# One load of the first layer's wq and wk in place of two, in a two-layer graph attention kernel

**Profile.** One profiled execution on the slowest core, in us unless ns is written; L12 is line 12 of the kernel. 1 busy time (PEld: TensorE's weight loads), 2 busy tenths in 40 slices (PEclk: granted clock), 3 DMA queues, 4 the chain that ended last, 5 costly groups with the idle time before them and its releaser, 6 DMA issues.

```text
span 84.5 us, 2026 instructions; the slowest of 8 cores (82.7 to 84.5 us)
## 1 busy us (share of the span) xinstructions
PE 73.8 (87%) x654; PEld 61.8 (73%) x654; DVE 65.3 (77%) x273; ACT 51.1 (61%) x196; POOL 44.3 (52%) x73
## 2 busy tenths in 40 slices
PE   4889799899998999799999999999999999969000
PEld 1174689699985997599899999978786898645000
DVE  1000175849699997999998999989989998897980
ACT  6000703740945464589999999999999972920200
POOL 4000540030380337640072996799997699984850
PEclk9999999999999999999999999999999999999955
DMA  2889989910000000000000000000000010051013
GB/s 29 223 152 309 315 288 336 291 69 5 8 0 0 0 4 0 4 8 0 0 0 0 8 0 4 0 8 4 0 4 0 8 62 0 0 186 61 1 62 124
DMA packets 3470, 5.43 MB, mean 64 GB/s; under 512 B 386, under 2 KB 1540, under 8 KB 3460
## 3 DMA queue, kind: packets, MB, share of 16 engines
q1 hardware_dynamic: 3460, 5.31, 21.1%
HBM read 4.26 MB, written 1.05 MB: 63 GB/s over the span
## 4 chain that ended last, share of the span: by engine, by line
PE 58%; DVE 12%; DMA 12%; issue 6%; SPq 3%; ACT 3%; POOL 1%; POOLq 1%; DVEq 0%
PE bank L701 25%; DMA xT_sb<-xT 12%; PE bank L890 9%; PE bank L861 9%; PE bank L875 5%; PE bank L853 4%; DVE act L573 3%; PE bank L887 3%; PE bank L802 2%; DVE stats L563 2%; PE bank L813 1%; DVE act L555 1%; SPq L239 1%; DVE v L641 1%; DVE act L649 1%
## 5 line engine op out<-in xcount | busy, mean ns | idle before, releaser
L451 ACT ACTIVATE prob<-bank,nmax 128x128 f32<-128x128 f32 x64 | 23.3, 449 | 0.5 <-DVE nmax L607 0.5
L451 ACT ACTIVATION_READ_ACCUMULATOR prob<-bank,nmax 128x1 f32 x64 | 17.6, 289 | 0.0
L358 POOL TENSOR_TENSOR prob<-prob,rinv 128x512 f32<-128x512 f32 x15 | 15.7, 1061 | 3.4 <-DVE rinv L614 3.3
L607 DVE CUSTOM_DVE_ANT_0 bank<-bank,mask_sb 128x128 f32<-128x128 f32 x64 | 16.2, 323 | 0.0
L327 POOL TENSOR_TENSOR rstd<-mean_var,mhalf_c 128x2 f32<-128x2 f32 x4 | 2.8, 694 | 12.4 <-DVE mean_var L569 12.4
L890 PE MATMUL bank<-wproj_sb,v 128*128 128x256 f32 x32 | 9.0, 405 | 0.0
L458 ACT COPY prob<-bank 128x512 f32<-128x512 f32 x14 | 8.2, 683 | 1.3 <-PE bank L861 1.2
L607 DVE DVE_READ_ACCUMULATOR2_ANT nmax<- 128x1 f32 x64 | 9.0, 140 | 0.0
L861 PE MATMUL bank<-ident,prob 128*128 128x128 f32 x64 | 8.3, 275 | 0.0
L322 POOL TENSOR_TENSOR rnorm<-ssq,mhalf_c 128x2 f32<-128x2 f32 x4 | 2.9, 719 | 9.4 <-ACT bank L428 9.4
L861 PEld LDWEIGHTS bank<-ident,prob 128*128 128x128 f32 x64 | 7.2, 141 | 0.8 <-issue 0.2
(11 more groups left out here) (106 smaller groups left out, 189.0 us busy)
## 6 DMA issues: line engine op xcount, KB each, us to landing
xT_sb<-xT SPq DMA_DIRECT2D x4, 256.0 KB, 8.2
act<-x SPq DMA_DIRECT2D x4, 256.0 KB, 10.2
out<-act SPq DMA_DIRECT2D x8, 128.0 KB, 1.7
wqk_sb<-wqk SPq DMA_DIRECT2D x2, 256.0 KB, 3.9
wqk_sb<-wqk SPq DMA_DIRECT2D x1, 512.0 KB, 11.0
wv0T_sb<-wv0T SPq DMA_DIRECT2D x1, 256.0 KB, 5.8
wv1w_sb<-wv1w SPq DMA_DIRECT2D x1, 256.0 KB, 10.8
vectors_sb<-vectors SPq DMA_DIRECT2D x1, 256.0 KB, 10.8
```

The costliest lines, as they stand in the source:

```text
L358: nc.gpsimd.tensor_tensor(prob[p][:, r], prob[p][:, r], rinv[p][:, r].unsqueeze(2).to_broadcast([N, J, N]), ALU.mult).then_inc(softmax_ste ...
L451: last = nc.scalar.activation(prob[p][:, r, j], bank[score_bank[p][r]][:, j * N:(j + 1) * N], ACT.Exp, bias=nmax[p][:, r, j:j + 1], scale= ...
L607: last = nc.vector.tensor_tensor_reduce(out=score, in0=score, in1=mask_sb[:], scale=-SCALE, scalar=LARGEST, op0=ALU.add, op1=ALU.min, accu ...
```

**Starting point.**

| what | before |
|---|---|
| time, median of 3 runs (lowest to highest) | 85.89 us (85.58 to 88.29) |
| profiled execution: its time, its span on the slowest core (5) | 86.6 us, 84.5 us |
| spans of cores 0 to 7 | 83.1, 83.4, 84.0, 83.1, 83.3, 84.5, 82.7, 83.4 us |
| median of one M product on cores 0 to 7 | 380, 634, 631, 380, 634, 634, 383, 380 ns |
| busy on core 5: TensorE, VectorE, ScalarE, GpSimd | 87%, 77%, 61%, 52% of the span |
| transfers on core 5 | 5.43 MB in 3470 packets |

**Computes.**

```python
def _L0_gnn_ref(neuron_states, adjacency, Wq, Wk, Wv):
    q = jnp.einsum('bnd,ed->bne', neuron_states, Wq)
    k = jnp.einsum('bnd,ed->bne', neuron_states, Wk)
    v = jnp.einsum('bnd,ed->bne', neuron_states, Wv)
    rel = jnp.einsum('bnd,bmd->bnm', q, k)
    rel = adjacency.T[None, :, :] * rel
    rel = rel / jnp.linalg.norm(rel, axis=2, keepdims=True)
    return jnp.einsum('bnm,bmd->bnd', rel, v)
...
x = _layernorm(x + _L0_gnn_ref(x, adj, Wq, Wk, Wv), axis=-1)
x = _layernorm(x + _L1_gnn_ref(x, w_qkv, w_proj, b_proj, ln_gamma, ln_beta, adj), axis=-1)
```

**Modification.** M's two chunks of weights lie in HBM as two blocks, `wqk0[e]`, each with 128 rows of 2 KB (wq and wk of one feature). The host now puts both chunks of a partition side by side, and one transfer with 128 rows of 4 KB loads them; it has one semaphore, on which the first chunk's products wait.

```diff
-        wqk0_loaded = sems("wqk0_loaded", C)
+        wqk0_loaded = sem("wqk0_loaded")
...
-            def load_wqk0(e):
-                sp.dma_start(wqk0_sb[:, e], wqk0[e]).then_inc(wqk0_loaded[e], DMA)
+            def load_wqk0():
+                sp.dma_start(wqk0_sb[:], wqk0).then_inc(wqk0_loaded, DMA)
...
-            load_wqk0(0); load_wqk0(1); load_xT(0); load_wv0T(); load_adj(); load_xT(1); load_x(0); load_xT(2)
+            load_wqk0(); load_xT(0); load_wv0T(); load_adj(); load_xT(1); load_x(0); load_xT(2)
...
             def make_m(e):
 
-                pe.wait_ge(wqk0_loaded[e], DMA)
+                if e == 0:
+                    pe.wait_ge(wqk0_loaded, DMA)
...
-    wqk0 = np.ascontiguousarray(np.stack([wq0, wk0], axis=1).reshape(features // 128, 128, 2, features))
+    wqk0 = np.stack([wq0, wk0], axis=1).reshape(features // 128, 128, 2, features)
+    wqk0 = np.ascontiguousarray(wqk0.transpose(1, 0, 2, 3))
```

**After the run.** Change in run time: +3.7%.

The change makes the kernel slower: 89.6 us median of four runs (88.56 to 90.08) against 87.09 us (85.58 to 93.29); the ratio is 1.037 (95% interval 1.019 to 1.055), so that it is slower is clear, and that it is so by over 2% nearly so. Every ratio here rests on the fast runs of either kernel, in this case 88.56 and 89.22 us against 85.58 and 85.89 us; the others, the profiled execution of 90.08 us among them, were some 1.5% or more above the fastest of their kernel. The parts of the profiled execution serve to show where the time goes, and its cores are compared with one another. In the run of 89.22 us, too, few cores set the time: two spanned 86.9 and 87.3 us, the other six 82.3 to 84.6.

The account below looks back on a forecast made before the run. TensorE's chain at the head, waiting for transfers, was taken to bound core 5, the slowest: +0.45 - 0.31, some +0.15 us, with the clock's cost already paid there. Forecast: no change, 86.1 us, 85.2 to 87.1 us in 8 of 10 cases.

Parts of the forecast that it names:

- The path: Program's head: TensorE waits for transfers, then runs M, pair 0's projection, values and relations; the change acts there.
- The wait: M waits for all 512 KB, landing at about 4.9 to 5.0 us; M starts some 0.45 us later.
- The price of the clock: M's products take 634 or 380 ns; the lower level costs some 0.7 us on a core, already paid by the slowest.
- the wait for ScalarE: After M, TensorE idles 0.31 us for ScalarE, held by pair 2's tokens; that much of the delay is swallowed.
- this very route: Longer gap keeps lower clock through next projection and first values, both twice as long; near 89 us, chance 0.13.

**Why the prediction was wrong.**

No change was forecast, 86.1 us; measured was a loss of 3.7% (interval 1.9 to 5.5), 88.6 and 89.2 us in the two runs that the ratio rests on.

**The path was right.** The prediction followed the change through M's start along the chain at the program's head. From the first layer's output on, every core of both kernels needs 69.0 to 69.5 us.

**The wait was right in kind, its size was not.** The step, that M now waits for all 512 KB, put the landing of the whole load at 4.9 to 5.0 us and M's start some 0.45 us later on the slowest core. With the change M started at 4.07 to 4.55 us on four cores and at 6.09 to 6.45 us on the other four; on the slowest one the start was 6.32 us instead of 4.50, so +1.82 us for +0.45. Saving an issue and half the rows did not bring the load in sooner on those four. A single load with rows of 2 KB landed as late (up to 6.4 us after its issue), so rows of 4 KB are not needed for the delay; its cause stays open.

**The size of the delay was not even what counted.** With the two loads kept and M merely made to wait for both, M started at 5.15 us at the latest and the kernel lost 3.6% all the same. How much of the change's own loss is due to the later landing can be read from two cores of one execution: with the load as late and the fast projection a core ended at 85.6 us, 1.1 us over the slowest of before; with the slow projection another ended at 88.0 us. A third, whose M started at 4.55 us and so within the range of before (3.71 to 4.58 us), had the slow projection and ended at 85.8 us.

**The price of the clock was the step that failed.** The prediction took it from M's own products: cores whose products there took 634 instead of 380 ns spanned at most 84.5 us, so the lower clock "costs some 0.7 us on a core, and the slowest already pays it". That held for a core whose clock has risen by the end of M, as on all eight before. What it left out is that the rise can come one group of products later still. On the slowest core the projection then cost 1.75 us more and the first values 0.49 us more; of this and of M's later start only 0.47 us came back, from the wait for ScalarE, for which the prediction had counted 0.31 us. The prediction named this very route as the strongest one to a slower kernel, with 89 us and a chance of 0.13 for slower by over 2%; it treated as an exception what needs only one core of eight. In each of the five kernels in which TensorE idled longer ahead of M, two to four cores of eight went that route.

The Trainium skill, "TensorE: Matmul & The Clock Gate", Part 1, says that "the default state is throttled, and activity releases the throttle"; that agrees with 1.97 us after 12 zero products on all sixteen cores of two kernels and 3.75 us after 3 on three cores of eight. The same section puts the cost of the ramp at under 1% of a typical kernel's span. Here three zero products fewer cost 2.8%; the measurement decides.

The Trainium skill, "DMA: Bandwidth & Descriptors", Rules for kernel authors, advises to merge many small transfers into a large one, and says that under 64 KB one pays mostly overhead. The two of this case had 256 KB, and merging them into one of 512 KB won nothing for the first consumer: it had been able to start on half of the data and now waits for all of it, and waiting for both, without the merging, cost 3.6%.

**What to carry to other kernels.**

In this kernel the load that feeds the first products was worth splitting, so that work can start on the first part; waiting for the whole cost 3.6% even with the two loads as they were. Where a kernel keeps TensorE busy with dummy products until its first data come, any change that moves that data has to be priced with the clock for the groups after the first one, and for the unluckiest of the cores, not for one: the time is a maximum over eight draws. A core that ended earlier than any in the profile of before (81.8 us) bought nothing. Dummy products until after the data had landed made this kernel indifferent to the change, at a price of 0.7%.

**What the hardware showed.**

Whether a core's clock rose in time was not a matter of the gap alone. With M waiting for both loads, core 4 idled 1.23 us ahead of M and ran M's eight products in 1.97 us; core 6 idled 1.17 us and ran them, and the next eight, in 3.75 us each. In the kernel before, core 5 idled 0.58 us and ran all of M at the slow durations, and the projection in 1.97 us. Nor was it one of late weights alone: core 7 with the change idled no longer ahead of M than core 2 before, and its projection was slow. Core 2 of before, and then core 7 of the change:

```profile
4.58 3.78 PE L725 MATMUL bank<-wqk_sb 128*128 128x256 f32 x8 [0.66 <-DMA wqk_sb<-wqk]
9.08 1.97 PE L693 MATMUL bank<-xT_sb,m_sb 128*128 128x256 f32 x8 [0.72 <-DVE m_sb L491]
```

```profile
4.55 3.78 PE L726 MATMUL bank<-wqk_sb 128*128 128x256 f32 x8 [0.64 <-DMA wqk_sb<-wqk]
9.06 3.75 PE L693 MATMUL bank<-xT_sb,m_sb 128*128 128x256 f32 x8 [0.72 <-DVE m_sb L491]
```

The level has to be read from durations in this part of the trace. The busy times of core 6 of the change by stretches (us, PE, PEld, DVE, ACT and POOL busy, granted clock, DMA share, GB/s) print a granted clock of 1.00 while the projection takes 3.75 us, against 1.97 us on core 5:

```profile
10.80:14.60 3.80, 3.78 (x9) 3.08 (x10) 0.00 (x0) 1.74 (x5) 0.72 (x1) 1.00 0.94 322
```

With the single load, one core of each pair of neighbours got its weights late. In the change's profile these were cores 1, 2, 5 and 6; with one load of 2 KB rows cores 0, 2, 5 and 7; in the change with 12 zero products cores 1, 2, 4 and 7 (4.7 to 4.9 us after the issue, the others 3.3 to 3.8). In every case it was exactly one of 0 and 1, of 2 and 3, of 4 and 5, of 6 and 7, and not the same ones. In the change's profile the late ones begin later: from 1.5 to 2.0 us core 0 moved data at 90 GB/s and core 1 none. The same view, core 0 and then core 1:

```profile
1.50:2.00 0.50, 0.50 (x2) 0.15 (x1) 0.00 (x0) 0.50 (x1) 0.29 (x4) 1.00 0.57 90
```

```profile
1.50:2.00 0.50, 0.50 (x2) 0.15 (x1) 0.00 (x0) 0.50 (x1) 0.29 (x4) 1.00 0.00 0
```

The Trainium skill, "HBM Reference", Specifications, says that the two cores of a pair share their memory's bandwidth. That just one of each two neighbours was late would fit such a sharing, but no run here isolates it. What makes one core wait, and why it did not show with the two loads of before (both had landed by 5.4 us on every core, also on core 1, which moved nothing ahead of 2.0 us there either), stays open.
